# Context ahead of the key or query tile, and output tiles one item sooner, in a two-layer cross-attention kernel

**Profile.** One profiled execution on the slowest core, in us unless ns is written; L12 is line 12 of the kernel. 1 busy time (PEld: TensorE's weight loads), 2 busy tenths in 40 slices (PEclk: granted clock), 3 DMA queues, 4 the chain that ended last, 5 costly groups with the idle time before them and its releaser, 6 DMA issues.

```text
span 886.1 us, 18161 instructions
## 1 busy us (share of the span) xinstructions
PE 818.3 (92%) x6140; PEld 730.5 (82%) x6140; DVE 599.8 (68%) x1169; ACT 531.9 (60%) x1229; POOL 359.0 (41%) x534
## 2 busy tenths in 40 slices
PE   4788998888899999999999977999999999999798
PEld 3667877677799899899989866998999899898688
DVE  4677676365676777677677765776776777677754
ACT  3556464634875676486577554774865776586432
POOL 2343322645533543353355344433533533443500
PEclk9699999999999999999999999999999999999999
DMA  5420000200100010010130000101101100010000
GB/s 193 164 74 25 1 2 21 63 14 1 36 25 25 28 34 25 24 47 12 36 132 26 25 13 12 37 18 32 48 14 37 33 26 24 14 47 1 1 24 25
DMA packets 17785, 31.89 MB, mean 36 GB/s; under 512 B 2481, under 2 KB 6066, under 8 KB 17202
## 3 DMA queue, kind: packets, MB, share of 16 engines
q1 hardware_dynamic: 17138, 26.77, 9.9%
q10 hardware_dynamic: 576, 4.19, 1.2%
HBM read 29.91 MB, written 1.05 MB: 35 GB/s over the span
## 4 chain that ended last, share of the span: by engine, by line
PE 75%; DVE 10%; issue 5%; ACT 4%; POOL 3%; SPq 2%; DMA 0%; ACTq 0%; DVEq 0%; POOLq 0%
PE ps_proj L1471 15%; PE ps_proj L1473 14%; PE ps_proj L1472 14%; PE ps_trans L1506 6%; PE ps_score L1471 4%; PE ps_score L1472 4%; PE ps_score L1473 4%; PE ps_ctx L1471 3%; PE ps_ctx L1472 3%; PE ps_ctx L1473 3%; DVE shift L1107 3%; PE ps_score L1606 1%; DVE stats L953 1%; POOL x_sb L467 1%; PE ps_score L1594 1%
## 5 line engine op out<-in xcount | busy, mean ns | idle before, releaser
L476 POOL TENSOR_SCALAR probs<-probs,rden 128x256 f32<-128x256 f32 x256 | 119.5, 479 | 233.8 <-DVE rden L1005 233.2
L660 ACT ACTIVATE probs<-ps_score,nmax 128x257 f32<-128x257 f32 x256 | 118.2, 471 | 4.6 <-DVE nmax L999 4.5
L447 POOL TENSOR_TENSOR w_lo<-w_raw,w_hi 128x512 fp32r<-128x512 f32 x72 | 93.8, 1304 | 60.5 <-ACT w_hi L627 60.5
L902 ACT ACTIVATE pt_hi<-ps_trans 128x512 fp32r<-128x512 f32 x128 | 76.9, 600 | 49.6 <-PE ps_trans L1506 49.3
L1411 DVE TENSOR_TENSOR pt_lo<-ps_trans,pt_hi 128x512 fp32r<-128x512 f32 x128 | 87.6, 685 | 23.4 <-ACT pt_hi L902 23.4
L999 DVE TENSOR_REDUCE nmax<-ps_score 128x2 f32<-128x514 f32 x128 | 86.6, 677 | 4.1 <-POOL x_sb L467 4.0
L1471 PE MATMUL ps_proj<-ht_hi,w_lo 128*128 128x512 f32 (+1 forms) x196 | 80.6, 411 | 7.4 <-DVE ht_lo L993 4.2
L1506 PE MATMUL ps_trans<-ident,probs 128*128 128x128 f32 x512 | 77.1, 273 | 4.9 <-DVE pt_lo L1411 4.7
L748 ACT ACTIVATE v_hi<-tmp 128x512 fp32r<-128x512 f32 x64 | 40.3, 632 | 63.9 <-DVE tmp L1179 63.9
L1471 PE MATMUL ps_score<-kt_hi,qt_lo 128*128 128x258 f32 x256 | 72.9, 285 | 5.3 <-DVE qt_lo L1366 3.9
L1471 PE MATMUL ps_ctx<-pt_hi,v_lo 128*128 128x256 f32 x256 | 74.4, 291 | 0.7 <-DVE cx_lo L1377 0.7
(11 more groups left out here) (190 smaller groups left out, 2491.3 us busy)
## 6 DMA issues: line engine op xcount, KB each, us to landing
w_raw<-in_weights SPq DMA_DIRECT2D x86, 256.0 KB, 2.7
vrow<-in_vrows ACTq DMA_DIRECT2D x2, 1024.0 KB, 5.3
x_sb<-in_x SPq DMA_DIRECT2D x4, 256.0 KB, 3.8
ct_raw<-in_ctxt SPq DMA_DIRECT2D x4, 256.0 KB, 4.0
vtmp<-in_vrows ACTq DMA_DIRECT2D x1, 1024.0 KB, 7.1
xn<-in_vrows ACTq DMA_DIRECT2D x1, 1024.0 KB, 8.0
rows<-in_rows SPq DMA_DIRECT2D x1, 640.0 KB, 5.7
out<-x_sb SPq DMA_DIRECT2D x2, 256.0 KB, 2.2
```

What stands on the lines that cost most here:

```text
L447: nc.gpsimd.tensor_tensor(w_lo[:, c:c + UNIT], w_raw[:, u % RING, :], w_hi[:, c:c + UNIT].bitcast(f32), ALU.subtract).then_inc(w_lo_ready, 1)
L476: last = nc.gpsimd.tensor_scalar(e, e, rden[:, n % LIVE, c:c + 1], 1.0, ALU.mult, ALU.mult)
L660: last = nc.scalar.activation(probs[:, n % LIVE, c, 0:width], score_banks(n, width)[:, c, :], ACT.Exp, bias=nmax[:, n % LIVE, c:c + 1], ac ...
L902: nc.scalar.activation(pt_hi[:, n % 2, :], ps_trans[:, :], ACT.Copy).then_inc(A.pt_hi, 1)
```

**Starting point.**

| | us |
|---|---|
| median of 3 runs | 890.81 (888.23 to 890.9) |
| the profiled execution | 887.95, span 886.1 |
| PE busy | 818.3 (92%) |
| DVE busy | 599.8 (68%) |
| ACT busy | 531.9 (60%) |
| POOL busy | 359.0 (41%) |
| chain that ended last | PE 75%, DVE 10%, issue 5%, ACT 4% |

**Computes.**

```python
def _cross_attention(q_in, kv_in, wq, bq, wk, bk, wv, bv, wo, bo, bias_k, bias_v):
    qh = (q_in @ wq + bq).reshape(b, q_len, H, K)        # H = 16, K = 128
    kh = (kv_in @ wk + bk).reshape(b, t, H, K)
    vh = (kv_in @ wv + bv).reshape(b, t, H, K)
    kh = jnp.concatenate([kh, jnp.broadcast_to(bias_k, (b, 1, H, K))], axis=1)
    vh = jnp.concatenate([vh, jnp.broadcast_to(bias_v, (b, 1, H, K))], axis=1)
    weights = jax.nn.softmax(jnp.einsum('bqhk,bthk->bhqt', qh, kh) / scale, axis=-1)
    ctx = jnp.einsum('bhqt,bthk->bqhk', weights, vh).reshape(b, q_len, H * K)
    return ctx @ wo + bo
x = x + _cross_attention(layer_norm(x), ctx, ...)        # "1a"
x = x + _cross_attention(layer_norm(x), ctx, ...)        # "1b"
x = x + gelu(layer_norm(x) @ w_fc1 + b_fc1) @ w_fc2 + b_fc2
```

**Modification.** In each long-head step the three engines' lists put the context of item n - 1 ahead of the kq tile instead of behind it. Output tiles 0 to 5 each move to the step before; 6 and 7 stay in step 16.

```diff
--- before.py
+++ after.py
@@ -256,7 +256,7 @@
         KQ_TILES = [(w, j, h) for j in range(GROUP + 1)
                     for w, h in ((("k", 0), ("k", 1), ("q", 0), ("q", 1)) if j % GROUP == 0 else
                                  (("k", 0), ("q", 0), ("k", 1), ("q", 1)))]
-        OUT_AT = {7: [0], 8: [1], 10: [2], 11: [3], 14: [4], 15: [5], 16: [6, 7]}
+        OUT_AT = {6: [0], 7: [1], 9: [2], 10: [3], 13: [4], 14: [5], 16: [6, 7]}
         KQ_AT = {n: 5 + n for n in range(ITEMS - GROUP - 1)}
         KQ_AT.update({ITEMS - GROUP + k: NKQ + k for k in range(LEAD)})
         FIRST_KQ = KQ_TILES[:LEAD] + [KQ_TILES[4], KQ_TILES[3]] + KQ_TILES[5:]
@@ -900,11 +900,11 @@
                             act.wait_ge(A.pv, first + max(0, n - 1) + SEED)
                             act.wait_ge(A.turned, first + n + 1 + SEED)
                             nc.scalar.activation(pt_hi[:, n % 2, :], ps_trans[:, :], ACT.Copy).then_inc(A.pt_hi, 1)
+                        if n > 0:
+                            context(n - 1)
                         for t in by_item[n]:
                             if tiles[t][0] != "o":
                                 kq_tile(it, t, tiles[t])
-                        if n > 0:
-                            context(n - 1)
                         if last and n == ITEMS and name == "1a":
                             for half in range(2):
                                 act.wait_ge(ATT["1b"].proj, half + 1 + SEED)
```

**After the run.** New time over old: 1.0284, so slower.

The change makes the kernel slower: 916.34 us median of 4 (914.02 to 918.12) beside 890.86 (888.23 to 893.54), ratio 1.0284, 95% interval 1.0246 to 1.0323, that is 25.5 us by the medians. The profiled execution took 918.12 us.

What follows compares the result with a forecast made beforehand. TensorE was taken to bound the long-head rounds. Six rounds' and two last rounds' waits summed to 13.2 + 7.2 = 20 us, less 4 us for catching up and sooner layer norms: 907 us, range 899 to 914.

Steps and rivals of the forecast that it cites:

- TensorE bounds these rounds, and reordering takes no work away: Long-head rounds: TensorE is busy 40.00 of 40 us, so reordering a step's work removes none of it.
- output tile 4 in an inner round: Six inner rounds: tile 4 waits some 1.1 us for its step's context instead of 0.3 to 0.45, +0.7 us each.
- the last rounds: Two last rounds: tiles 4 and 5 each wait about 1.5 to 1.9 us, replacing one 1.36 us wait, +2.1 us.
- step 11, bare of its output tile: Step 11 of a round, keeping neither tile, costs 2.16 us, 0.28 us over its issue.
- 0.2 us a round for weight splits: ScalarE ends its tile copy 0.3 us later in a step, which may cost 0.2 us a round before weight splits.
- the last context: Each of eight rounds: with tile 5 gone ahead, TensorE waits about 1.0 us for the probabilities' low half.
- the 4 us taken off: Taken off the 20 us sum: waits let other engines catch up, and sooner output tiles start layer norms sooner.

**Why the direction was right and the time too low.**

The forecast was 907 us (899 to 914) and the kernel took 916.34, 25.5 us over before, where 16 were forecast.

**The main cause.** Output tiles 4 and 5 of each round moved one step ahead. Put back alone, everything else of the change kept, they bring the kernel to 894.89 us from 916.34: 21.5 of the 25.5 us (20.3 us against the kernel before as measured alongside). In all eight rounds tile 5 no longer fills the time in which item 15's probabilities are split and context 14 is copied, so step 15 of an inner round took as long as before with a tile of 1.44 us less in it. Both tiles now read a context of their own step: tile 4 waits for it in all eight rounds, tile 5 in the two last ones, where no key or query tile lies between. TensorE idles 10.5 us ahead of contexts and 13.0 us ahead of these tiles, 0.7 and 0.0 before.

**Right: TensorE bounds these rounds, and reordering takes no work away.** An inner window of 40 us was 40.00 us busy and is 38.75 now. With the order alone, and the output tiles where they were, the kernel took 893.73 us beside 889.72, ratio 1.0039 (1.0018 to 1.0060): nothing won, and a few microseconds lost.

**Right: output tile 4 in an inner round.** Some 1.1 us of wait were expected where 0.3 to 0.45 stood, 0.7 us more. The row shows 1.07 us of idle, and step 13 lost 0.86 us net of the tile's 1.44 (5.30 beside 3.00 us). The reason given, that the copies of the context stand behind those of the newest probabilities, was shown for half of it: with the context's copies ahead of them in steps 13 and 14 the tile started 0.59 us sooner, and the kernel took 909.11 us. The other half is the time that the context and its own two copies take.

**Right, a little low: the last rounds.** Waits of 1.5 to 1.9 us were expected at output tiles 4 and 5 and 2.1 us of loss. The rows show 1.70 and 1.83 us of idle, and steps 13 and 14 together lost 2.4 us net of the tile that came in.

**Right: step 11, bare of its output tile.** It was forecast to take 2.16 us, 0.28 over its issue, and takes 2.17.

**Right in size, in one place only: 0.2 us a round for weight splits.** Steps 1 to 10 of an inner round, which hold three of the splits, are 37.01 us before and 38.43 - 1.44 = 36.99 after. With the order alone step 13, behind the split of step 12, grew by 0.29 us in four inner rounds, by 0.20 in the other two and by nothing in the last rounds. In the whole change this lies inside the 0.86 us of step 13.

**Wrong in size: the last context.** The prediction let it wait for item 15's low half alone, which ends 2.0 us after the transposes, and had 1.0 us of wait a round. It starts 2.58 us after them and the step loses 1.44 us, because the context also needs the one context bank, and context 14's low half (778.20 to 778.68) is written only behind item 15's (777.59 to 778.28). With a bank of its own for context 15 it started at 2.09 us, when its own low half was ready, and the kernel took 912.06 us. The missed 0.44 us in each of eight rounds are about 3.5 us that the sum did not have. The data were there: the program states the wait on the context before, and the same copies stood in the same order in the trace before (context 14's low half from 751.95 to 752.43, item 15's to 752.03).

**Wrong, and the step that failed most: the 4 us taken off.** The terms added up to 20 us, and 4 were taken off because the waits would let the other engines catch up and the layer norms would start sooner. No such gain shows. From the last transposes to the end of the program it took 63.8 us before and 63.7 after: an output tile of 1.44 us left that stretch and the last context's wait of 1.44 us came in. Between the attentions, from the last transposes of the first to the first of the second, it took 42.03 before and 43.87 after. In both stretches the clock was lower after (0.97 beside 1.00 and 0.88 beside 0.96), so a gain of a microsecond or so could be hidden. In the last round the sooner start of a layer norm even stood in the way: its statistics ran on VectorE ahead of item 14's low half, which started at 849.95 although its high half had ended at 849.32:

```profile
848.72 0.60 ACT L902 ACTIVATE pt_hi<-ps_trans 128x512 fp32r<-128x512 f32 x1 [1.79 <-PE ps_trans L1506]
...
849.02 0.75 DVE L953 BATCH_NORM_STATS2 stats<-x_sb 128x6 f32<-128x256 f32 x2
...
849.95 0.67 DVE L1411 TENSOR_TENSOR pt_lo<-ps_trans,pt_hi 128x512 fp32r<-128x512 f32 x1
```

Without the discount and with the bank's 3.5 us the sum is about 24 us; counted by step over the eight rounds the traces have 6 x 2.57 + 2 x 4.1 = 23.6 us.

**Open: the last 2 us or so, and the clock.** Between the attentions the granted clock was 0.88 after and 0.96 before; its two levels in the rows are 1.00 and 0.50, so more of that stretch ran at 1.2 GHz in place of 2.4. The kernel with a bank of its own for context 15 needed 41.61 us there, at 0.96:

```profile
519.46:563.34 43.88, 31.96 (x155) 26.30 (x154) 26.39 (x51) 17.99 (x34) 19.14 (x24) 0.88 0.04 12
```

```profile
517.39:559.00 41.61, 29.71 (x154) 24.06 (x153) 26.31 (x51) 18.00 (x34) 19.13 (x24) 0.96 0.04 13
```

The first row is the kernel after, the second that variant; their instruction lists are the same there but for context 15's bank. Some 0.5 us of the 2.27 between them is that bank, and the rest goes with the clock as far as these rows show. The order alone had 0.88 too, and 44.10 us, which may be half of its 4.0 us. Repeated executions say more than single profiles. Over the whole span the mean granted clock was 0.980 or 0.981 in all four executions of the kernel after; of 25 executions of the kernel before, 20 had 0.985 to 0.988 (one more, at 0.560, took 1336.05 us), and there the time goes with it, from about 888.4 us at 0.988 to 895.2 us at 0.977, some 0.6 us for each 0.001. By that estimate the clock is worth about 3 us of the 25.5. What lowers it stays open: just ahead of these stretches the two kernels are alike (TensorE busy 5.69 of 9.35 us after, 5.73 of 9.40 us in the variant), yet the clock fell to 0.50 at 519.5 us in the one and stayed at 1.00 in the other. The Trainium skill ("TensorE: Matmul & The Clock Gate", "What's actually happening") has the chip throttle the engine after idle time; the rows agree as far as TensorE is busy only 31.96 of 43.88 us in this stretch, while an inner window, busy 38.75 of 40 us, kept 1.00.

**What to carry to other kernels.**

Work that only seems to be late may be the filler of a wait: before it is moved forward, ask what then stands between a producer and its reader, above all at the end of a round and in its last iteration, where other filler has run out. Price a wait from every semaphore of the waiting instruction, the reuse of a buffer as well as its data, and follow each through the consumer engines' lists in their order: a copy that is ready goes when those listed ahead of it have gone. Do not take a discount for slack that no row shows on the path.

**What the runs showed of the hardware.**

The releaser named by a row can be wrong or missing where the wait is plain: one output tile's wait (1.53 us) was put down to GpSimd and one (1.70 us) to "issue", and the tiles started 0.24 and 0.11 us after the end of the VectorE copy that they need. TensorE started 0.06 us after the low half of the probabilities in one case (773.12 to 773.18) and 0.11 to 0.24 us after a context's in others. ScalarE began a copy 0.48 us after the start of one that took 0.61 us (768.52, 769.00), so two copies in a row cost less than their two durations. The Trainium skill ("Perfetto Trace Analysis", "DVE / Act Engine Instruction (TENSOR_ADD, Activation, etc)") has a reported duration run until the write is acknowledged, and lets the next instruction begin its prefetch before that; the 0.13 us by which these two rows overlap agrees.
